# Attention scores from two 256-column products per head, with q stacked on the rows and k doubled by GpSimd

## The chip, the cores and the metric

The kernel runs on one core of one Trainium2 chip. The metric is device time in microseconds, from the launch of the one program to its end. In the profile PE is TensorE's matmul, PEld its weight load, DVE is VectorE, ACT ScalarE, POOL GpSimd and SP the engine that issues most DMAs.

## The reference

32 images of 192 channels and 64 x 64 pixels pass through two residual layers. The first normalises, makes q, k and v with a 1 x 1 convolution, adds 5 x 5 depthwise convolutions, and attends inside stripes of 64 x 4 pixels (256 tokens) with 4 heads of 48 channels. The second is a 55 x 55 depthwise convolution with a generated filter. The change touches the attention only:

```
q = im2cswin(conv2d(q, w_q5, b_q5, pad=2, groups=DIM) + cape)
k = im2cswin(conv2d(k, w_k5, b_k5, pad=2, groups=DIM) + cape)
vw = im2cswin(v)
q = q * SCALE
attn = jnp.einsum('whqd,whkd->whqk', q, k)
attn = jax.nn.softmax(attn, axis=-1)
out = jnp.einsum('whqk,whkd->whqd', attn, vw)
```

## The kernel before

Five stages run one after the other: the filter, the projection, the depthwise convolutions, the attention and the long convolution, with a small stage of statistics before the last. `attention_phase` (L741) works through 512 windows (16 for each of 32 images, 256 tokens each). There is no scheduler: each engine has a program written out by hand, and semaphores between them set the order.

A window's q and k are first copied together by GpSimd (`stage_qk`, L873), turned by TensorE so that channels lie on the 128 rows (`turn`, L945), and taken out of PSUM in two parts: an upper part in the type that TensorE multiplies at full rate, by ScalarE (`upper_q` L1042, `upper_k` L1045), and the rest of it by VectorE (`lower_q` L1112, `lower_k` L1117). Two heads share the rows, one on rows 0 to 63 (e = 0) and one on rows 64 to 127 (e = 1), `own(e)` in the code. The keys' tiles kz_hi and kz_lo have a plane for each head e that is zero on the other head's rows, so a product with q over all 128 rows gives the scores of both heads side by side in 512 columns. A unit u (0 to 3) is one pair of heads and one half of the 256 queries; `score` (L949) makes it of three products:

```
pe.matmul(out, q_hi[p][:, queries], keys(kz_hi), start=True, stop=False)
pe.matmul(out, q_lo[p][:, queries], keys(kz_hi), start=False, stop=False)
m = pe.matmul(out, q_hi[p][:, queries], keys(kz_lo), start=False, stop=True)
```

VectorE takes the maximum (`rowmax`, L1106), ScalarE the exponential (`exps`, L1066), TensorE turns the probabilities (`turn_probs`, L969), VectorE and ScalarE copy them (`take_probs`, L1123 and L1052), TensorE multiplies them with v (`weigh`, L985, in two halves of a window), ScalarE copies the output (`take_out`, L1060), TensorE turns it back (`turn_back`, L997), VectorE divides by the sum (`scale`, L1130 and L1133), and GpSimd adds it to the sum of input and cape (`finish`, L902).

TensorE's order in window n is: score(n, 2), turn_probs(n, 0), weigh(n-1, 1), score(n, 3), turn_probs(n, 1), turn_back(n-1, 1), turn(n+2), score(n+1, 0), turn_probs(n, 2), weigh(n, 0), score(n+1, 1), turn_probs(n, 3), turn_back(n, 0). So the first two scores of a window are made in the window before.

GpSimd's order in turn w is: `stage_qk(w+2)`, `stage_v(w+1)` (L883), `sum_cx(w+1)` (L890), `finish(w-1)`. The tiles of v are two, so `stage_v(w+1)` waits (semaphore pv) until both halves of `weigh` of window w-1 are done. `finish(w-1)` waits for VectorE's `scale` of that window. The SP queue only loads and stores whole half images; the change does not touch it.

Of the kernel before, what the change touches and what calls it, by code (L numbers as in the profile page):

```python
# [22 lines left out]
P = 128  # L23
# [717 lines left out]
def attention_phase(nc, a, qkv, qkc, x1, stats):  # L741
# [5 lines left out]
    with ExitStack() as ctx:  # L747
# [15 lines left out]
        q_hi = [sb(f"c_q_hi{i}", [P, 2 * TOKENS], F32R) for i in range(2)]  # L763
        q_lo = [sb(f"c_q_lo{i}", [P, 2 * TOKENS], F32R) for i in range(2)]
# [23 lines left out]
        (id_landed, cleared, qk_staged, v_staged, cx_summed, x1_made, turned, turned_hi, turned_lo, scores,  # L788
         maxed, expd, probs_turned, pv, out_sb, backed, inverted, scaled, bn_done) = (sem("c_" + n) for n in (
             "id_landed", "cleared", "qk_staged", "v_staged", "cx_summed", "x1_made", "turned", "turned_hi",  # L790
# [61 lines left out]
        def _(pool):  # L852
            for p in range(2):
                pool.memset(qk[p][:, :, :, :], 0.0).then_inc(cleared, 1)
                pool.memset(vs[p][:, :, :, :], 1.0).then_inc(cleared, 1)
                pool.memset(kz_hi[p][:, :, :, :].bitcast(F32), 0.0).then_inc(cleared, 1)
# [4 lines left out]
            pool.wait_ge(cleared, 8)  # L861
# [30 lines left out]

            def finish(i, w):

                h = w // HW
                if w % HW == 0:
                    pool.wait_ge(x1_stored[h], i * 16 + 16)
                    if not (isinstance(i, int) and i == 0):
                        pool.wait_ge(bn_done, i * 2 + (h - 1))
                pool.wait_ge(scaled, i * 16 + (w + 3))  # L900
                pool.wait_ge(cx_summed, i * 16 + (w + 1))
                pool.tensor_tensor(pair(x1t[h][:, :], w % HW),  # L902
                                   attn[w % 2][:, :].rearrange("p (b h d) -> p b h d", b=2, h=HEADS),
                                   pair(rcx[h][:, 0, :], w % HW), ALU.add).then_inc(x1_made, 1)
# [21 lines left out]
            sum_cx(0, 0)  # L926
            image(0, True, False)
# [6 lines left out]
        def _(pe):  # L934


            def turn(n, p):

                pe.wait_ge(qk_staged, n + 1)
                if not (isinstance(n, int) and n == 0):  # L940
                    pe.wait_ge(turned_lo, n * 3)
# [7 lines left out]
            def score(n, u, p):  # L949

                two, b = u // 2, u % 2
                if u == 0:
                    pe.wait_ge(turned_lo, n * 3 + 3)
                if not (isinstance(n, int) and n * 4 + u < 2):
                    pe.wait_ge(expd, n * 8 + 2 * (u - 1))
                out = ps_s[:, u % 2, :]
                queries = slice(two * TOKENS + b * P, two * TOKENS + (b + 1) * P)
                keys = lambda t: t[p][:, two, :, :].rearrange("p e t -> p (e t)")
                pe.matmul(out, q_hi[p][:, queries], keys(kz_hi), start=True, stop=False)
                pe.matmul(out, q_lo[p][:, queries], keys(kz_hi), start=False, stop=False)  # L960
                m = pe.matmul(out, q_hi[p][:, queries], keys(kz_lo), start=False, stop=True)  # L961
# [141 lines left out]
        def _(dve):  # L1103
# [5 lines left out]
            def lower_q(n, p):  # L1109

                dve.wait_ge(turned_hi, n * 3 + 1)
                dve.scalar_tensor_tensor(q_lo[p][:, :], ps_t[:, 0, :], SCALE, q_hi[p][:, :].bitcast(F32),  # L1112
                                         ALU.mult, ALU.subtract).then_inc(turned_lo, 1)

            def lower_k(n, p, e):
                dve.wait_ge(turned_hi, n * 3 + (2 + e))
# [459 lines left out]
```

## Time and profile before

| what | value |
|---|---|
| median of 3 runs | 13,784.93 us (13,774.96 to 13,785.68) |
| the profiled execution, its own time | 13,782.02 us |
| its span | 13,780.3 us, 1.7 us less than its time |
| TensorE matmul busy over the span | 96% |
| VectorE, ScalarE, GpSimd busy over the span | 81%, 60%, 36% |
| mean granted clock of TensorE | 0.990 |

The busy shares are averages over stages with different limits. The rows below take the attention alone. A line of the timeline gives start, duration, engine, line of the code and operation, what it writes and reads, and in brackets how long its engine had been idle and who ended that. A weight load runs beside the matmul before it, and matmul records overlap their neighbours, so the distance between the starts of matmuls, not the duration, is their cost.

### The profile page before, as it was taken

The page shows a single profiled execution, that of the slowest core. Times are in us where ns is not written, and L with a number is a line of the kernel's source. Part 1 is how long each engine was busy: PE and PEld are TensorE (multiplying, and loading weights), DVE is VectorE, ACT ScalarE, POOL GpSimd, SP SyncE. Part 2 cuts the span into 40 slices and gives each one's busy share as a digit, 9 for nine tenths or more (in the row PEclk, how much of TensorE's full clock was granted, in tenths as well). Part 3 has the DMA queues.
Part 4 walks back from the last instruction along what each step waited for, and adds up shares of the span by engine and source line. Part 5 has one row for each costly group of instructions (what it writes and reads, how often), then busy time and mean ns, then how long its engine had stood idle before and what let it go on. Part 6 is the DMA issues. An engine that isn't in the chain of part 4 may idle for free. (4 is left out here: it accounts for less than half of the span.)

```text
span 13780.3 us, 232173 instructions
## 1 busy us (share of the span) xinstructions
PE 13293.6 (96%) x75776; PEld 11022.1 (80%) x75776; DVE 11159.9 (81%) x14321; ACT 8256.3 (60%) x10990; POOL 4977.2 (36%) x4380
## 2 busy tenths in 40 slices
PE   6999989999999899999999999969999999999999
PEld 5999967777777677777777777759999999999999
DVE  5666656666666688888888888879999999999999
ACT  4777733333333577777777777735555555555555
POOL 1111122222222466666666666623333333333332
PEclk9999999999999999999999999989999999999999
DMA  5999888888887555555555555444444444544443
GB/s 157 256 255 257 243 264 262 261 261 260 261 261 254 143 141 140 142 139 142 141 140 138 140 139 139 116 116 126 127 129 114 127 126 127 129 115 127 126 127 90
DMA packets 1788987, 2327.31 MB, mean 169 GB/s; under 512 B 43522, under 2 KB 1544898, under 8 KB 1739074
## 3 DMA queue, kind: packets, MB, share of 16 engines
q1 hardware_dynamic: 1702658, 1839.83, 44.5%
q0 software_dynamic: 86016, 484.84, 15.9%
q14 instruction: 302, 2.47, 0.1%
q8 instruction: 11, 0.18, 0.0%
HBM read 1507.09 MB, written 817.40 MB: 169 GB/s over the span
## 5 line engine op out<-in xcount | busy, mean ns | idle before, releaser
L77 PE MATMUL e_ps<-e_xh,e_th 128*128 128x480 f32 (+7 forms) x8640 | 2947.7, 341 | 70.1 <-DVE e_xl L1459 69.7
L79 PE MATMUL e_ps<-e_xh,e_tl 128*128 128x480 f32 (+7 forms) x8640 | 2955.2, 342 | 0.0
L78 PE MATMUL e_ps<-e_xl,e_th 128*128 128x480 f32 (+7 forms) x8640 | 2948.3, 341 | 0.0
L1106 DVE TENSOR_REDUCE c_nmax<-c_ps_s 128x2 f32<-128x512 f32 x2048 | 1407.0, 687 | 764.5 <-PE c_ps_s L961 710.8
L1066 ACT ACTIVATE c_prob<-c_ps_s,c_nmax 128x256 f32<-128x256 f32 x4096 | 1717.6, 472 | 407.8 <-DVE c_nmax L1106 380.9
L1397 POOL TENSOR_TENSOR e_g<-e_t 128x3777 f32<-128x3777 f32 x192 | 1246.1, 6490 | 1433.4 <-DVE e_xl L1459 1410.4
L77 PEld LDWEIGHTS e_ps<-e_xh,e_th 128*128 128x128 f32 x8640 | 1621.7, 188 | 158.3 <-DVE e_xl L1459 73.9
L78 PEld LDWEIGHTS e_ps<-e_xl,e_th 128*128 128x128 f32 x8640 | 1623.9, 188 | 86.7
L79 PEld LDWEIGHTS e_ps<-e_xh,e_tl 128*128 128x128 f32 x8640 | 1622.4, 188 | 80.6
L1429 ACT ACTIVATE e_th<-e_g 128x1920 fp32r<-128x1920 f32 x384 | 1581.5, 4118 | 7.3 <-PE e_ps L79 3.7
L674 ACT ACTIVATE b_th<-b_t 128x384 fp32r<-128x384 f32 x576 | 522.7, 907 | 1716.5 <-PE b_ps L79 1675.0
L77 PE MATMUL b_ps<-b_xh,b_th 128*128 128x512 f32 x3456 | 1484.9, 430 | 50.7 <-DVE b_xl L689 50.7
L1456 DVE TENSOR_TENSOR e_tl<-e_g,e_th 128x1920 fp32r<-128x1920 f32 x384 | 1521.6, 3962 | 9.2 <-ACT e_th L1429 5.1
L79 PE MATMUL b_ps<-b_xh,b_tl 128*128 128x512 f32 x3456 | 1491.7, 432 | 0.0
L78 PE MATMUL b_ps<-b_xl,b_th 128*128 128x512 f32 x3456 | 1488.1, 431 | 0.0
L654 POOL DMA_DIRECT2D b_t<-in_w x1152 | 595.1, 517 | 2142.7 <-DVE b_tl L686 2040.0
L969 PEld LDWEIGHTS c_ps_p<-c_ident,c_prob 128*128 128x128 f32 x8192 | 1018.1, 140 | 282.6 <-issue 0.8
L969 PE MATMUL c_ps_p<-c_ident,c_prob 128*128 128x128 f32 x8192 | 1225.7, 272 | 0.0
L1429 ACT ACTIVATE e_th<-e_t 128x1920 fp32r<-128x1920 f32 x192 | 783.4, 4080 | 721.6 <-PE e_ps L79 669.0
L467 ACT ACTIVATE a_tok<-a_ps 128x576 f32<-128x576 f32 x832 | 956.5, 1191 | 398.4 <-PE a_ps L525 374.2
L902 POOL TENSOR_TENSOR c_x1t<-c_attn,c_rcx 128x384 f32<-128x384 f32 x512 | 624.1, 1219 | 1431.3 <-DVE c_attn L1133 1425.9
L985 PE MATMUL c_ps_w<-c_probT,c_v 128*64 128x256 f32 x8192 | 1110.0, 392 | 0.6 <-issue 0.3
(151 smaller groups left out, 27677.7 us busy)
## 6 DMA issues: line engine op xcount, KB each, us to landing
e_t<-kpad POOLq DMA_DIRECT2D x384, 944.8 KB, 10.6
b_t<-in_w POOLq DMA_DIRECT2D x1152, 96.0 KB, 5.8
q<-a_tok SPq DMA_DIRECT2D x32, 3072.0 KB, 17.0
k<-a_tok SPq DMA_DIRECT2D x64, 1536.0 KB, 10.1
v<-a_tok SPq DMA_DIRECT2D x32, 3072.0 KB, 20.0
b_raw_v<-v SPq DMA_DIRECT2D x24, 4096.0 KB, 29.3
b_raw_q<-q SPq DMA_DIRECT2D x24, 4096.0 KB, 17.6
b_raw_k<-k SPq DMA_DIRECT2D x24, 4096.0 KB, 31.8
```

Of the source, the lines that this page charges most:

```text
L77: pe.matmul(out, w_hi, x_hi, start=start, stop=False)
L78: pe.matmul(out, w_hi, x_lo, start=False, stop=False)
L79: return pe.matmul(out, w_lo, x_hi, start=False, stop=stop)
L467: act.activation(place(k), product(k), ACT.Copy).then_inc(prod_free[slot(k)], 1)
L902: pool.tensor_tensor(pair(x1t[h][:, :], w % HW), attn[w % 2][:, :].rearrange("p (b h d) -> p b h d", b=2, h=HEADS), pair(rcx[h][:, 0, :], ...
L969: m = pe.transpose(ps_p[:, u % 2, e * TOKENS + kb * P:e * TOKENS + (kb + 1) * P], prob[:, u, e, kb * P:(kb + 1) * P], ident[:, :])
L985: m = pe.matmul(ps_w[HP * e:HP * (e + 1), 0:TOKENS], vs[p][:, kb, 2 * two + e, :], probT[two][:, e, kb, :, :].rearrange("p b t -> p (b t)" ...
L1066: act.activation(prob[:, h, b, :], ps_s[:, h % 2, b * TOKENS:(b + 1) * TOKENS], ACT.Exp, bias=nmax[:, h, b:b + 1]).then_inc(expd, 1)
L1106: dve.tensor_reduce(nmax[:, h, :], ps_s[:, h % 2, :].rearrange("p (b t) -> p b t", b=2), AX.X, ALU.max, negate=True).then_inc(maxed, 1)
L1397: pool.tensor_tensor(g[:, :], t[p][:, 0:TL55 - PW], t[p][:, PW:TL55], ALU.subtract).then_inc(g_made, 1)
L1429: act.activation(taps(th[s][:, :]), matrices(p, s), ACT.Copy).then_inc(hi, 1)
L1456: dve.tensor_tensor(taps(tl[s][:, :]), matrices(j % 2, s), taps(th[s][:, :].bitcast(F32)), ALU.subtract).then_inc(lo, 1)
```

## The change

`score` makes a head's 256 columns from two products in place of a share in three of 512. The new tile qs has a plane for each head e: the upper part of that head's q stands on its own rows, `own(e)`, and the rest on the other head's rows, `own(1 - e)`. kz_hi now has the upper part of a head's keys on both halves of the rows, so one product over 128 rows sums upper times upper and rest times upper; the second product, with kz_lo (still zero on the other head's rows), adds upper times rest. `upper_q` and `lower_q` each become two instructions of 64 rows. The copy of kz_hi from one half of the rows to the other is made by GpSimd (`double`), between `sum_cx` and `finish`; TensorE waits for it (semaphore doubled) before the first score of a window. The clearing of kz_hi at the start is gone.

```diff
+            def double(i, w):
+                pool.wait_ge(cx_summed, i * 16 + (w + 1))
+                for e in range(2):
+                    pool.wait_ge(turned_hi, i * 64 + (4 * w + 3 + e))
+                    if e:
+                        pool.wait_ge(doubled, i * 32 + (2 * w + 1))
+                    pool.sem_inc(passed, 1)
+                    pool.tensor_copy(kz_hi[w % 2][own(1 - e), :, e, :], kz_hi[w % 2][own(e), :, e, :]).then_inc(doubled, 1)
+                pool.wait_ge(doubled, i * 32 + (2 * w + 2))
...
                     if w + 1 < 2 * HW:
                         stage_v(i, w + 1)
                         sum_cx(i, w + 1)
+                        double(i, w + 1)
...
                 if u == 0:
-                    pe.wait_ge(turned_lo, n * 3 + 3)
+                    pe.wait_ge(turned_lo, n * 4 + 4)
+                    pe.wait_ge(doubled, n * 2 + 2)
...
-                pe.matmul(out, q_hi[p][:, queries], keys(kz_hi), start=True, stop=False)
-                pe.matmul(out, q_lo[p][:, queries], keys(kz_hi), start=False, stop=False)
-                m = pe.matmul(out, q_hi[p][:, queries], keys(kz_lo), start=False, stop=True)
+                for e in range(2):
+                    out = ps_s[:, u % 2, e * TOKENS:(e + 1) * TOKENS]
+                    pe.matmul(out, qs[p][:, e, queries], kz_hi[p][:, two, e, :], start=True, stop=False)
+                    m = pe.matmul(out, qs[p][:, e, queries], kz_lo[p][:, two, e, :], start=False, stop=True)
...
-                act.activation(q_hi[p][:, :], ps_t[:, 0, :], ACT.Copy, scale=SCALE).then_inc(turned_hi, 1)
+                for e in range(2):
+                    act.activation(qs[p][own(e), e, :], ps_t[own(e), 0, :], ACT.Copy, scale=SCALE).then_inc(turned_hi, 1)
...
-                dve.wait_ge(turned_hi, n * 3 + 1)
-                dve.scalar_tensor_tensor(q_lo[p][:, :], ps_t[:, 0, :], SCALE, q_hi[p][:, :].bitcast(F32),
-                                         ALU.mult, ALU.subtract).then_inc(turned_lo, 1)
+                for e in range(2):
+                    dve.wait_ge(turned_hi, n * 4 + (1 + e))
+                    dve.scalar_tensor_tensor(qs[p][own(1 - e), e, :], ps_t[own(e), 0, :], SCALE,
+                                             qs[p][own(e), e, :].bitcast(F32), ALU.mult, ALU.subtract).then_inc(turned_lo, 1)
```

GpSimd's queue in the loop over images, one turn of `image`, before: the copies of q and k (L873), of v (L883), `sum_cx` (L890) and `finish` (L902), with the semaphores that each waits for.

```order
L873 COPY c_qk1<-c_rqk0 128x8x48 [waits c_turned]
L873 COPY c_qk1<-c_rqk0 128x8x48
L881 REGISTER_ALU
L883 COPY c_v0<-c_rv0 128x8x48 [waits c_pv]
L890 TENSOR_TENSOR c_rcx0<-c_rcx0 128x2x192
L900 REGISTER_ALU
L902 TENSOR_TENSOR c_x1t0<-c_attn0,c_rcx0 128x2x192 [waits c_cx_summed,c_scaled]
```

The same turn after the change (line numbers of the changed kernel: L872 is `stage_qk`, L882 `stage_v`, L889 `sum_cx`, L900 the doubling, L912 `finish`).

```order
L872 COPY c_qk0<-c_rqk1 128x8x48 [waits c_turned]
L872 COPY c_qk0<-c_rqk1 128x8x48
L882 COPY c_v1<-c_rv1 128x8x48 [waits c_pv]
L889 TENSOR_TENSOR c_rcx1<-c_rcx1 128x2x192
L894 REGISTER_ALU
L896 REGISTER_ALU [waits c_cx_summed]
L900 COPY c_kz_hi1<-c_kz_hi1 64x2x256 [waits c_turned_hi]
L896 REGISTER_ALU
L898 REGISTER_ALU [waits c_turned_hi]
L900 COPY c_kz_hi1<-c_kz_hi1 64x2x256 [waits c_doubled]
L901 REGISTER_ALU
L912 TENSOR_TENSOR c_x1t0<-c_attn1,c_rcx0 128x2x192 [waits c_cx_summed,c_scaled,c_doubled]
```

The two copies stand behind the copy of v and `sum_cx`, and ahead of `finish`; the wait on pv stays ahead of them all.

TensorE's queue in the loop, from the first score of the next window to the first half of `weigh`, before (L955 and L965 set up waits):

```order
L953 REGISTER_ALU
L955 ISA [waits c_turned_lo]
L959 MATMUL c_ps_s<-c_kz_hi0,c_q_hi0 128x512 [waits c_expd]
L960 MATMUL c_ps_s<-c_kz_hi0,c_q_lo0 128x512
L961 MATMUL c_ps_s<-c_kz_lo0,c_q_hi0 128x512
L965 REGISTER_ALU
L966 REGISTER_ALU [waits c_expd]
L969 MATMUL c_ps_p<-c_ident,c_prob 128x128 [waits c_probs_sb0]
L969 MATMUL c_ps_p<-c_ident,c_prob 128x128 x3
L985 MATMUL c_ps_w<-c_probT0,c_v1 64x256 [waits c_probs_sb1,c_out_sb,c_probs_sb0,c_v_staged]
```

The same place after (L973 and L974 are the products, L982 `turn_probs`, L998 `weigh`):

```order
L966 REGISTER_ALU
L967 ISA [waits c_turned_lo]
L969 ISA [waits c_doubled]
L973 MATMUL c_ps_s<-c_kz_hi0,c_qs0 128x256 [waits c_expd]
L974 MATMUL c_ps_s<-c_kz_lo0,c_qs0 128x256
L973 MATMUL c_ps_s<-c_kz_hi0,c_qs0 128x256
L974 MATMUL c_ps_s<-c_kz_lo0,c_qs0 128x256
L978 REGISTER_ALU
L982 MATMUL c_ps_p<-c_ident,c_prob 128x128 [waits c_probs_sb0,c_expd]
L982 MATMUL c_ps_p<-c_ident,c_prob 128x128 x3
L998 MATMUL c_ps_w<-c_probT0,c_v1 64x256 [waits c_probs_sb1,c_out_sb,c_probs_sb0,c_v_staged]
```

The wait on the doubling stands ahead of the first product, and so ahead of `turn_probs` and `weigh` behind it.

## Rows read from the trace of the kernel before

**Rows 1.** Stretches: length, busy PE, PEld, DVE, ACT, POOL, granted clock, DMA, GB/s.

```profile
4590.00:4600.00 10.00, 4.47 (x20) 3.84 (x19) 3.10 (x5) 2.68 (x6) 5.46 (x6) 0.67 0.94 245
...
6000.00:7000.00 1000.00, 992.15 (x6550) 719.80 (x6549) 820.45 (x1757) 759.80 (x1755) 606.89 (x586) 1.00 0.53 137
```

**Rows 2.** The maxima: count, ns min/median/max, first and last start.

```profile
L1106 DVE TENSOR_REDUCE c_nmax<-c_ps_s x2048: 670/691/694, 4585.4 to 8964.4; 128x2 f32<-128x512 f32 x187
```

**Rows 3.** Timeline of one window: start us, us, engine, line, operation, idle before.

```profile
6502.12 0.86 POOL L883 COPY c_v<-c_rv 128x384 f32<-128x384 f32 x1 [0.41 <-issue]
...
6502.95 1.58 POOL L890 TENSOR_TENSOR c_rcx<-c_rcx 128x384 f32<-128x384 f32 x1
...
6504.22 0.19 PEld L959 LDWEIGHTS c_ps_s<-c_kz_hi,c_q_hi 128*128 128x128 f32 x1
...
6505.22 0.69 DVE L1106 TENSOR_REDUCE c_nmax<-c_ps_s 128x2 f32<-128x512 f32 x1 [1.16 <-PE c_ps_s L961]
...
6506.66 0.56 DVE L1133 TENSOR_TENSOR c_attn<-c_ps_o,c_rden 128x384 f32<-128x384 f32 x1
...
6507.16 0.37 ACT L1060 ACTIVATE c_outT<-c_ps_w 128x256 f32<-128x256 f32 x1
6507.30 1.22 POOL L902 TENSOR_TENSOR c_x1t<-c_attn,c_rcx 128x384 f32<-128x384 f32 x1 [2.77 <-DVE c_attn L1133]
...
6507.71 0.25 PEld L997 LDWEIGHTS c_ps_o<-c_ident,c_outT 128*128 128x128 f32 x2
...
6508.43 1.65 POOL L873 COPY c_qk<-c_rqk 128x384 f32<-128x384 f32 x2
...
6509.53 1.08 PE L985 MATMUL c_ps_w<-c_probT,c_v 128*64 128x256 f32 x8
...
6510.79 0.86 POOL L883 COPY c_v<-c_rv 128x384 f32<-128x384 f32 x1 [0.71 <-PE c_ps_w L985]
...
6511.59 1.56 POOL L890 TENSOR_TENSOR c_rcx<-c_rcx 128x384 f32<-128x384 f32 x1
```

**Rows 4.** Timeline of the last stage, TensorE's matmuls, same columns.

```profile
10035.28 0.29 PE L77 MATMUL e_ps<-e_xh,e_th 128*128 128x288 f32 x1
...
10036.08 0.39 PE L77 MATMUL e_ps<-e_xh,e_th 128*128 128x512 f32 x1
...
10036.77 0.37 PE L77 MATMUL e_ps<-e_xh,e_th 128*128 128x480 f32 x1
```

**Rows 5.** The same stretch, weight loads.

```profile
10035.28 0.19 PEld L78 LDWEIGHTS e_ps<-e_xl,e_th 128*128 128x128 f32 x1
10035.42 0.19 PEld L79 LDWEIGHTS e_ps<-e_xh,e_tl 128*128 128x128 f32 x1
```

**Rows 6.** Groups by line, 6,000 to 7,000 us: shapes, count | busy us, mean ns.

```profile
L1117 DVE TENSOR_TENSOR c_kz_lo<-c_ps_t,c_kz_hi 64x512 fp32r<-64x512 f32 x234 | 159.8, 683 | 3.6
...
L1045 ACT ACTIVATE c_kz_hi<-c_ps_t 64x512 fp32r<-64x512 f32 x234 | 137.6, 588 | 2.9
```

**Rows 7.** GpSimd's copy in the projection: ns min/median/max, first and last start.

```profile
L336 POOL CAST a_rest_hi<-a_rest_both x64: 3885/3908/3914, 166.5 to 1701.9; 64x2048 fp32r<-64x2048 f32 x64
```

**Rows 8.** GpSimd's groups by line, whole span: count | busy us, mean ns.

```profile
L873 POOL COPY c_qk<-c_rqk 128x384 f32<-128x384 f32 x1024 | 839.4, 856 | 13.3 <-DMA c_rqk<-k_conv 13.3
...
L856 POOL MEMSET c_kz_hi<- 128x1024 f32 x2 | 1.9, 948 | 0.0
...
L855 POOL MEMSET c_v<- 128x512 f32 x2 | 1.0, 520 | 0.0
```

**Rows 9.** Timeline of TensorE at the stage's start, after a wait.

```profile
4597.59 1.97 PE L945 MATMUL c_ps_t<-c_ident,c_qk 128*128 128x128 f32 x8 [5.53 <-POOL c_qk L873]
...
4599.78 0.63 PE L960 MATMUL c_ps_s<-c_kz_hi,c_q_lo 128*128 128x512 f32 x1
4600.21 0.63 PE L961 MATMUL c_ps_s<-c_kz_lo,c_q_hi 128*128 128x512 f32 x1
...
4601.58 1.08 PE L985 MATMUL c_ps_w<-c_probT,c_v 128*64 128x256 f32 x8
```

More of the change, by code:

```diff
@@ L755, in attention_phase @@
         vs = [sb(f"c_v{i}", [P, 2, HEADS, HP]) for i in range(2)]
-        q_hi = [sb(f"c_q_hi{i}", [P, 2 * TOKENS], F32R) for i in range(2)]
-        q_lo = [sb(f"c_q_lo{i}", [P, 2 * TOKENS], F32R) for i in range(2)]
+        qs = [sb(f"c_qs{i}", [P, 2, 2 * TOKENS], F32R) for i in range(2)]
         kz_hi = [sb(f"c_kz_hi{i}", [P, 2, 2, TOKENS], F32R) for i in range(2)]
@@ L787, in attention_phase @@
         probs_sb = [sem(f"c_probs_sb{i}") for i in range(2)]
-        (id_landed, cleared, qk_staged, v_staged, cx_summed, x1_made, turned, turned_hi, turned_lo, scores,
+        (id_landed, cleared, doubled, qk_staged, v_staged, cx_summed, x1_made, turned, turned_hi, turned_lo, scores,
          maxed, expd, probs_turned, pv, out_sb, backed, inverted, scaled, bn_done) = (sem("c_" + n) for n in (
-             "id_landed", "cleared", "qk_staged", "v_staged", "cx_summed", "x1_made", "turned", "turned_hi",
+             "id_landed", "cleared", "doubled", "qk_staged", "v_staged", "cx_summed", "x1_made", "turned", "turned_hi",
              "turned_lo", "scores", "maxed", "expd", "probs_turned", "pv", "out_sb", "backed", "inverted", "scaled", "bn_done"))
@@ L855, in _ @@
                 pool.memset(vs[p][:, :, :, :], 1.0).then_inc(cleared, 1)
-                pool.memset(kz_hi[p][:, :, :, :].bitcast(F32), 0.0).then_inc(cleared, 1)
                 pool.memset(kz_lo[p][:, :, :, :].bitcast(F32), 0.0).then_inc(cleared, 1)
@@ L860, in _ @@
             pool.sem_inc(x1_made, 2)
-            pool.wait_ge(cleared, 8)
+            pool.wait_ge(cleared, 6)
             def stage_qk(i, w):
@@ L917, in image @@
                         sum_cx(i + 1, 0)
+                        double(i + 1, 0)
                     if w:
@@ L926, in _ @@
             sum_cx(0, 0)
+            double(0, 0)
             image(0, True, False)
@@ L940, in turn @@
                 if not (isinstance(n, int) and n == 0):
-                    pe.wait_ge(turned_lo, n * 3)
+                    pe.wait_ge(turned_lo, n * 4)
                 for s in range(2):
@@ L952, in score @@
                 if u == 0:
-                    pe.wait_ge(turned_lo, n * 3 + 3)
+                    pe.wait_ge(turned_lo, n * 4 + 4)
+                    pe.wait_ge(doubled, n * 2 + 2)
                 if not (isinstance(n, int) and n * 4 + u < 2):
                     pe.wait_ge(expd, n * 8 + 2 * (u - 1))
-                out = ps_s[:, u % 2, :]
                 queries = slice(two * TOKENS + b * P, two * TOKENS + (b + 1) * P)
-                keys = lambda t: t[p][:, two, :, :].rearrange("p e t -> p (e t)")
-                pe.matmul(out, q_hi[p][:, queries], keys(kz_hi), start=True, stop=False)
-                pe.matmul(out, q_lo[p][:, queries], keys(kz_hi), start=False, stop=False)
-                m = pe.matmul(out, q_hi[p][:, queries], keys(kz_lo), start=False, stop=True)
+                for e in range(2):
+                    out = ps_s[:, u % 2, e * TOKENS:(e + 1) * TOKENS]
+                    pe.matmul(out, qs[p][:, e, queries], kz_hi[p][:, two, e, :], start=True, stop=False)
+                    m = pe.matmul(out, qs[p][:, e, queries], kz_lo[p][:, two, e, :], start=False, stop=True)
                 m.then_inc(scores, 1)
@@ L1109, in lower_q @@
             def lower_q(n, p):
-                dve.wait_ge(turned_hi, n * 3 + 1)
-                dve.scalar_tensor_tensor(q_lo[p][:, :], ps_t[:, 0, :], SCALE, q_hi[p][:, :].bitcast(F32),
-                                         ALU.mult, ALU.subtract).then_inc(turned_lo, 1)
+                for e in range(2):
+                    dve.wait_ge(turned_hi, n * 4 + (1 + e))
+                    dve.scalar_tensor_tensor(qs[p][own(1 - e), e, :], ps_t[own(e), 0, :], SCALE,
+                                             qs[p][own(e), e, :].bitcast(F32), ALU.mult, ALU.subtract).then_inc(turned_lo, 1)
             def lower_k(n, p, e):
-                dve.wait_ge(turned_hi, n * 3 + (2 + e))
+                dve.wait_ge(turned_hi, n * 4 + (3 + e))
                 dve.tensor_tensor(kz_lo[p][own(e), :, e, :], ps_t[own(e), 1, :].rearrange("p (a t) -> p a t", a=2),
```

## The prediction

> **What bounds the kernel now.** The change touches one of the five stages, the attention, which the profile's 40 slices place between about 4,580 and 8,970 us. The first reading is the busy time by engine inside it, since the page's averages mix stages with different limits: in 1,000 us of steady state TensorE works 992, VectorE 820, ScalarE 760, GpSimd 607, at a granted clock of 1.00 [rows 1]. So TensorE sets the pace, at 8.55 us for a window: the maxima of the scores, four to a window, begin at 4585.4 and end their series at 8964.4, 2,048 of them, and 4,379 / 512 = 8.55 [rows 2].
>
> The second reading is the timeline of one window, because TensorE's queue is one fixed order and what matters is who it meets there. Call D the moment at which it starts the first score of the next window (weight load of L959 at 6504.22 [rows 3]). From there it goes to the second half of `weigh` (L985 at 6509.53, over at 6510.61), that is D + 6.39. GpSimd starts `stage_v` 0.18 later (L883 at 6510.79) and `sum_cx` behind it. One window earlier the same two ended at 6502.95 + 1.58 = 6504.53 [rows 3], 0.31 after TensorE had begun the first score at 6504.22. Today nobody minds: what they make is wanted much later. GpSimd then idles 2.77 us before `finish` (L902 at 6507.30 [rows 3]). This hole looks large enough for two copies; the question is whether it lies early enough.
>
> **What the change does to TensorE's own work.** A head's score was three products of 512 columns and becomes four of 256. In the last stage, which runs the same type of matmul back to back, three of 512 columns take 10036.08 to 10036.77, 0.23 each, and six of 288 columns take 10035.28 to 10036.08, 0.133 each [rows 4]. A straight line through both gives 0.119 at 256 columns. So a score goes from 3 x 0.23 = 0.69 to 4 x 0.119 = 0.476 us, 0.214 less, 0.86 less for the four of a window. The other end: each product brings its own weight load, and a load lasts 0.19 by its row; if loads set the pitch, a score would take 4 x 0.19 = 0.76, a loss of 0.07. But at 288 columns loads start 0.14 apart although each lasts 0.19 [rows 5], so they overlap; I take 0.119.
>
> **What it adds elsewhere.** `upper_q` becomes two activations of 64 rows and 512 columns in place of one of 128, and `lower_q` two instructions of VectorE likewise. The rows of that size, which the kernel has for k, take 588 and 683 ns [rows 6]; with the one of today no cheaper than a half, this adds at most 0.59 us per window on ScalarE, which works 6.5 of 8.55, and 0.68 on VectorE, 7.0 + 0.7 = 7.7 per window [rows 1], under any period that is forecast below. ScalarE's two stand behind `turn`, ahead of the wait described next. Both lie beside other work and cost nothing as long as the period stays above 7.7. Dropping the clearing of kz_hi saves about 2 us once.
>
> **The doubling.** GpSimd gets two copies of 64 rows x 512 columns per window, each behind a wait, in the place between `sum_cx` and `finish`. No such copy is in the trace. The nearest row is the projection's copy of 64 rows x 2,048 columns to the same type, 3,908 ns; by its code every second one goes from the upper to the lower rows, and none stands out (the fastest is 3,885, the slowest 3,914 [rows 7]). The two clearings of 512 and 1,024 columns, 520 and 948 ns [rows 8], give a fixed part of 2 x 520 - 948 = 92 ns. So one copy is 92 + (3,908 - 92) / 4 = 1,046 ns. Bounds: the clearing itself, 0.52, which reads nothing; and the strided copy of L873, 856 ns for 384 columns [rows 8], scaled to 512, 1.14. I take 1.05, since the projection's copy has the same rows, type and inner layout. Each wait costs about 0.1: `finish` begins 0.08 after the result that it waits for (6506.66 + 0.56 to 6507.30 [rows 3]). With one ahead of each copy and one on TensorE the doubling is 0.3 + 2 x 1.05 = 2.39 us.
>
> **Where it lies.** TensorE now waits for both copies at D, and everything in its queue stands behind that wait: the score, then `turn_probs`, `weigh`, the second score and so on. But GpSimd gets to the copies only after `stage_v`, which waits for the second half of `weigh` of the window before. This closes a ring with one window per turn: first score, `weigh`, `stage_v`, `sum_cx`, two copies, first score. Its length:
> - D to the end of `weigh`: 6.39 today. Three scores lie in it. The saving of the second is lost, because behind it `turn_back` (L997 at 6507.71) waits for ScalarE's copy of the output (L1060, 6507.16 + 0.37 [rows 3]), which hangs on the first score alone. Two count: 6.39 - 2 x 0.214 = 5.96.
> - to `stage_v`: 0.18.
> - `stage_v` and `sum_cx`: 2.41 from 6502.12 to 6504.53, 2.36 one window later [rows 3]: 2.38.
> - the doubling: 2.39.
>
> Together 10.91 us against 8.55. A second ring runs beside it: first score, maximum (L1106 at 6505.22), the scaling on VectorE, `finish` (6507.30), `stage_qk` (6508.43 with 1.65, so 6510.08 [rows 3]), then `stage_v`. It would reach `stage_v` at D + 5.86 - 0.21 = 5.65, half a microsecond before the first ring's 5.96 + 0.18 = 6.14, so it does not set the pace, but it takes over if `weigh` comes earlier. Cutting only the first ring would thus gain at most 0.5. 512 windows x 2.36 = 1,208 us. The profiled execution took 13,782.0 (span 13,780.3, 1.7 around it), 3 under the median of the runs; 13,785 + 1,208 = **14,993**.
>
> The Trainium skill (GPSIMD Engine Reference, 4.1 Engine selection) calls one-input work on this engine "roughly line-rate". At the 1.2 GHz that its section 1 lists, an estimate from the page is 512 / 1.2 = 0.43 us a copy, a ring of 9.67 and 14,358; the row of 3,908 ns for 2,048 columns, 1.9 ns each, speaks against it.
>
> **The rivals.**
> *Cheap copies.* If the copy streams like the clearing does, 0.52 each, the ring is 10.91 - 2 x 0.53 = 9.85, and the time 13,785 + 512 x 1.30 = 14,451. For it: rows are contiguous, unlike L873's. Against: the row of the projection is contiguous too and costs 1.9 ns a column. The page's sentence above belongs to this rival.
> *The clock falls.* TensorE would idle 10.91 - (8.48 - 0.86) = 3.3 us of each window, most of it in one piece. At the stage's start it idled 5.53 us and came back at half rate, 1.2 of 2.4 GHz (the granted clock of those 10 us is 0.67 [rows 1]): matmuls of 512 columns from 4599.78 on last 0.63 in place of 0.39 (10036.08 [rows 4]) and follow at 0.43, until the `weigh` at 4601.58 takes its usual 1.08 [rows 9]. That is 4 us at half rate, 2 us lost. In every window it gives up to 13,785 + 512 x 4.36 = 16,017; in one window of four 15,249. Against it: the gap is shorter than the one in the row. The Trainium skill (TensorE: Matmul & The Clock Gate, HAM oscillation) tells of loops in which a wait in every turn brings the array back at half rate; no run here yet shows such a loop.
> *Weight loads set the pitch.* Scores of 0.76 then lengthen the ring by 2 x 0.284: 11.48, 15,285. In this case the change does not shorten TensorE's work at all. The loads that overlap [rows 5] speak against it.
> *The hole hides it, and the kernel gets faster.* If both copies were done whenever TensorE gets to the first score, TensorE would stay the bound and save 0.86 per window: 512 x 0.86 = 440, so 13,345. It decides at 6504.22 on the timeline: the copies would have to end before, 2.7 us earlier than `sum_cx` (6504.53) and 2.39 of doubling allow. Only if `stage_v` no longer had to wait for `weigh`, or the copies stood ahead of it in GpSimd's queue, would that be; neither is in the order of the code.
>
> **How the numbers follow.** Forecast 0.62; cheap copies 0.10; clock 0.15, a third of it mild; weight loads 0.07; faster 0.06. The copy's upper bound gives a ring of 11.09 and 15,085; three waits at 0.05 more, 77 on top. The range 14,430 to 15,400 holds the forecast with its bounds, cheap copies, weight loads and the mild clock, 0.84. About 0.2% (28 us) is what a measurement can tell from no change: faster by more 0.06, within 0.01, slower 0.93.
>
> **What would show it.** Right: TensorE's first product of a window waits for GpSimd's copy in every window, about 2.5 to 3 us, and the maxima follow each other so that a window takes 10.9; the copies last about 1.05 and start right behind `sum_cx`, which starts behind the `stage_v` that `weigh` releases; TensorE's busy share in the stage falls to about 70% while 256-column products follow at 0.12. Wrong: copies near 0.5 or above 1.2; a granted clock under 1 in the stage; VectorE, not TensorE or GpSimd, without idle time; or no wait on the doubling at all, which would refute the ring.

## The result, and the profile after

| what | before | after |
|---|---|---|
| median of the runs | 13,785.31 us (13,774.96 to 13,786.19) | 14,723.06 us (14,690.92 to 14,731.15) |
| ratio, 95% interval | 1 | 1.068 (1.066 to 1.070) |
| profiled execution, span | 13,780.3 us | 14,689.2 us |
| a window of the attention | 8.55 us | 10.33 us |

The change makes the kernel 938 us slower; 14,993 was forecast. Line numbers in this section are those of the changed kernel. The same stretch as in [rows 1] (length, busy PE, PEld, DVE, ACT, POOL, granted clock, DMA, GB/s):

```profile
6000.00:7000.00 1000.00, 825.78 (x5764) 594.73 (x5760) 764.19 (x1537) 686.82 (x1537) 609.79 (x673) 0.96 0.45 115
```

No engine is near full now. TensorE falls from 992 to 826, and its clock from 1.00 to 0.96. Its two largest waits in this stretch (us in total, times, longest):

```profile
PE c_ps_o L1010 <- ACT c_outT L1074: 68.2, 90, 3.1
PE c_ps_s L973 <- POOL c_kz_hi L900: 64.8, 77, 1.9
```

The maxima (against [rows 2]) and the new copies, each with count, ns min/median/max and first and last start:

```profile
L1120 DVE TENSOR_REDUCE c_nmax<-c_ps_s x2048: 670/692/695, 4589.8 to 9878.6; 128x2 f32<-128x512 f32 x187
```

```profile
L900 POOL CAST c_kz_hi<-c_kz_hi x1024: 604/610/612, 4587.1 to 9870.2; 64x512 fp32r<-64x512 f32 x171
```

(9,878.6 - 4,589.8) / 512 = 10.33 us a window. A copy takes 0.61, not the forecast 1.05. One turn on the timeline, against [rows 3]:

```profile
6513.93 0.38 PE L973 MATMUL c_ps_s<-c_kz_hi,c_qs 128*128 128x256 f32 x1 [0.96 <-POOL c_kz_hi L900]
...
6514.71 0.69 DVE L1120 TENSOR_REDUCE c_nmax<-c_ps_s 128x2 f32<-128x512 f32 x1 [2.38 <-PE c_ps_s L974]
...
6518.76 1.08 PE L998 MATMUL c_ps_w<-c_probT,c_v 128*64 128x256 f32 x8
...
6520.02 0.86 POOL L882 COPY c_v<-c_rv 128x384 f32<-128x384 f32 x1 [0.30 <-PE c_ps_w L998]
...
6520.85 1.55 POOL L889 TENSOR_TENSOR c_rcx<-c_rcx 128x384 f32<-128x384 f32 x1
...
6522.65 0.60 POOL L900 CAST c_kz_hi<-c_kz_hi 64x512 fp32r<-64x512 f32 x1 [0.24 <-POOL c_rcx L889]
...
6523.42 0.61 POOL L900 CAST c_kz_hi<-c_kz_hi 64x512 fp32r<-64x512 f32 x1 [0.17 <-POOL c_kz_hi L900]
...
6524.16 0.38 PE L973 MATMUL c_ps_s<-c_kz_hi,c_qs 128*128 128x256 f32 x1 [1.29 <-POOL c_kz_hi L900]
```

Read it as a ring that comes back to where it began. First score to the end of `weigh`: 6513.93 to 6519.84, 5.91. To `stage_v`: 0.18. `stage_v` and `sum_cx`: 6520.02 to 6522.40, 2.38. Doubling, up to TensorE's next first product: 6522.40 to 6524.16, 1.76. Together 10.23 us, with TensorE released by the copy at both ends. The next turn is the same ring, but shorter:

```profile
6528.64 1.08 PE L998 MATMUL c_ps_w<-c_probT,c_v 128*64 128x256 f32 x8
...
6534.05 0.38 PE L973 MATMUL c_ps_s<-c_kz_hi,c_qs 128*128 128x256 f32 x1 [0.37 <-POOL c_kz_hi L900]
```

`weigh` is over at 6529.72, 5.56 after the first score at 6524.16, and the whole turn takes 9.89. TensorE's loop holds two windows, and where it turns, one score starts 0.31 us late without a wait that the profile shows (at 6517.65), so longer and shorter turns alternate. Measured between the second copies, ordinary windows take 10.20 or 9.86, 10.05 on average; the mean of 10.33 has longer windows in it (below, under the filled gap).

### The profile page after: what moved, and what is told of

Its sections match the earlier page's. It is cut to its first block and busy times, and to the rows that moved or that the text cites. A ratio compares the mean times of both kernels' runs of the same rounds, so it can differ in the third digit from the quotient of the medians.

```text
span 14689.2 us, 240030 instructions
## 1 busy us (share of the span) xinstructions
PE 13309.3 (91%) x77824; PEld 11012.6 (75%) x77824; DVE 11642.8 (79%) x14833; ACT 8586.1 (58%) x11502; POOL 5569.0 (38%) x5402
## 5 line engine op out<-in xcount | busy, mean ns | idle before, releaser
L973 PE MATMUL c_ps_s<-c_kz_hi,c_qs 128*128 128x256 f32 x4096 | 1287.9, 336 | 452.5 <-POOL c_kz_hi L900 343.4
L973 PEld LDWEIGHTS c_ps_s<-c_kz_hi,c_qs 128*128 128x128 f32 x4096 | 784.3, 191 | 1053.5 <-ACT c_prob L1080 765.5
L912 POOL TENSOR_TENSOR c_x1t<-c_attn,c_rcx 128x384 f32<-128x384 f32 x512 | 624.7, 1220 | 1676.1 <-DVE c_attn L1148 1676.1
L982 PE MATMUL c_ps_p<-c_ident,c_prob 128*128 128x128 f32 x8192 | 1258.1, 277 | 0.0
```

The lines of the kernel that those rows point to most:

```text
L912: pool.tensor_tensor(pair(x1t[h][:, :], w % HW), attn[w % 2][:, :].rearrange("p (b h d) -> p b h d", b=2, h=HEADS), pair(rcx[h][:, 0, :], ...
L973: pe.matmul(out, qs[p][:, e, queries], kz_hi[p][:, two, e, :], start=True, stop=False)
L982: m = pe.transpose(ps_p[:, u % 2, e * TOKENS + kb * P:e * TOKENS + (kb + 1) * P], prob[:, u, e, kb * P:(kb + 1) * P], ident[:, :])
```

## The experiments

The theory on record is that ring. The first experiments try it; the second group was made because the first came out otherwise than expected.

### The copies left out, or made for nobody

In the first kernel the copies and TensorE's wait for them are gone; in the second the copies go to a tile that nobody reads.

```diff
-                        double(i, w + 1)
...
-                    pe.wait_ge(doubled, n * 2 + 2)
```

> The two copies and TensorE's wait on them are left out, kz_hi is zero on the other head's rows as in the kernel before (so the product of the rest of q with the upper part of k is missing from the scores). Ring theory: TensorE's own saving alone, 0.86 us a window, 13,345 us. Rival (four weight loads, or the second instruction of upper_q and lower_q, eat the saving): 13,785 or more.

```diff
-                    pool.tensor_copy(kz_hi[w % 2][own(1 - e), :, e, :], kz_hi[w % 2][own(e), :, e, :]).then_inc(doubled, 1)
+                    pool.tensor_copy(spare[own(1 - e), :, :], kz_hi[w % 2][own(e), :, e, :]).then_inc(doubled, 1)
...
-                    pe.wait_ge(doubled, n * 2 + 2)
```

> The two copies run at the same place in GpSimd's queue but write into a spare tile, and TensorE does not wait for them (the same product is missing from the scores as without the copies). Ring theory: GpSimd's work is off the path, within 60 us of the run without copies, about 13,350. Rival (GpSimd is too full, whoever waits for the copies): close to the changed kernel, 14,500 to 14,720.

Measured: 14,172.47 us (1.029, 1.028 to 1.031) and 14,173.14 (1.029, 1.028 to 1.031). The second is as fast as the first, so it is TensorE's wait that costs, 1.068 against 1.029, some 530 us, and not GpSimd's work. The first breaks the forecast of what lies behind the ring: without any copy the kernel is still 403 us slower than before. The timeline without copies shows why:

```profile
6502.88 0.69 DVE L1117 TENSOR_REDUCE c_nmax<-c_ps_s 128x2 f32<-128x512 f32 x1 [0.94 <-PE c_ps_s L971]
...
6504.90 1.41 DVE L1124 SCALAR_TENSOR_TENSOR c_qs<-c_ps_t,c_qs 64x512 fp32r<-64x512 f32 x2
...
6509.07 1.40 DVE L1129 TENSOR_TENSOR c_kz_lo<-c_ps_t,c_kz_hi 64x512 fp32r<-64x512 f32 x2
6510.50 0.69 DVE L1117 TENSOR_REDUCE c_nmax<-c_ps_s 128x2 f32<-128x512 f32 x1
6510.53 1.10 PE L956 MATMUL c_ps_t<-c_ident,c_qk 128*128 128x128 f32 x8 [0.33 <-DVE c_kz_lo L1129]
...
6512.13 0.69 DVE L1117 TENSOR_REDUCE c_nmax<-c_ps_s 128x2 f32<-128x512 f32 x1 [0.94 <-PE c_ps_s L971]
```

From 6502.88 to the end of `lower_k` at 6510.47 VectorE works without a gap (7.59 us). It takes one more maximum, waits 0.94 for a score, and starts the same row 9.25 us later. The score that it waits for stands on TensorE behind `turn`, and `turn` waits for VectorE's last `lower_k`: a second ring, through VectorE.

### Was that ring there before?

The kernel before, its VectorE and the two operations of TensorE that close the ring, in a window like that one:

```profile
6599.92 0.69 DVE L1106 TENSOR_REDUCE c_nmax<-c_ps_s 128x2 f32<-128x512 f32 x1 [1.25 <-PE c_ps_s L961]
6600.53 0.68 DVE L1123 COPY c_probT<-c_ps_p 128x512 f32<-128x512 f32 x1
...
6601.83 0.68 DVE L1112 SCALAR_TENSOR_TENSOR c_q_lo<-c_ps_t,c_q_hi 128x512 fp32r<-128x512 f32 x1
...
6605.02 1.40 DVE L1117 TENSOR_TENSOR c_kz_lo<-c_ps_t,c_kz_hi 64x512 fp32r<-64x512 f32 x2
...
6606.47 1.09 PE L945 MATMUL c_ps_t<-c_ident,c_qk 128*128 128x128 f32 x8
...
6607.32 0.48 PE L959 MATMUL c_ps_s<-c_kz_hi,c_q_hi 128*128 128x512 f32 x1
...
6607.87 0.39 PE L961 MATMUL c_ps_s<-c_kz_lo,c_q_hi 128*128 128x512 f32 x1
...
6608.30 0.69 DVE L1106 TENSOR_REDUCE c_nmax<-c_ps_s 128x2 f32<-128x512 f32 x1 [1.16 <-PE c_ps_s L961]
```

VectorE runs from 6599.92 to 6606.42, 6.50; `turn` starts 0.05 later, the score follows, and 1.88 after `lower_k`'s end VectorE starts the next turn: 8.38, where the mean window is 8.55. `turn` shows no wait, because TensorE happens to arrive just then, so in the busy times TensorE looks like the bound alone. Three kernels that change one thing of the kernel before test it.

```diff
-                dve.scalar_tensor_tensor(q_lo[p][:, :], ps_t[:, 0, :], SCALE, q_hi[p][:, :].bitcast(F32),
-                                         ALU.mult, ALU.subtract).then_inc(turned_lo, 1)
+                for e in range(2):
+                    m = dve.scalar_tensor_tensor(q_lo[p][own(e), :], ps_t[own(e), 0, :], SCALE, q_hi[p][own(e), :].bitcast(F32),
+                                                 ALU.mult, ALU.subtract)
+                m.then_inc(turned_lo, 1)
```

> The kernel before, with the one instruction of VectorE that makes the lower part of q written as two of 64 rows; nothing else changes. If VectorE was as good as a bound of the kernel before (its chain of maxima, copies of probabilities, scaling and lower parts turns once in about 8.5 us), each window becomes longer by the second instruction, 0.68 us: 13,785 + 512 x 0.68 = 14,133, a range of 14,000 to 14,170. If TensorE alone set the pace and VectorE had the 1.5 us per window to spare that its busy time of 820 in 1,000 seems to leave, as the prediction took it, nothing changes: 13,785.

```diff
-                act.activation(q_hi[p][:, :], ps_t[:, 0, :], ACT.Copy, scale=SCALE).then_inc(turned_hi, 1)
+                for e in range(2):
+                    m = act.activation(q_hi[p][own(e), :], ps_t[own(e), 0, :], ACT.Copy, scale=SCALE)
+                m.then_inc(turned_hi, 1)
```

> The kernel before, with the one activation that makes the upper part of q written as two of 64 rows; nothing else changes. The second activation takes 0.59 us. If ScalarE lies beside the ring (its two pieces stand ahead of the lower parts, which VectorE takes late), nothing or little changes: 13,785, at most 13,850. If ScalarE, too, is in the chain that sets the window, each window gets up to 0.59 longer, 14,090, and then the second activation is part of what the kernel without copies lost.

```diff
-                pe.matmul(out, q_hi[p][:, queries], keys(kz_hi), start=True, stop=False)
-                pe.matmul(out, q_lo[p][:, queries], keys(kz_hi), start=False, stop=False)
-                m = pe.matmul(out, q_hi[p][:, queries], keys(kz_lo), start=False, stop=True)
+                for e in range(2):
+                    out = ps_s[:, u % 2, e * TOKENS:(e + 1) * TOKENS]
+                    pe.matmul(out, q_hi[p][:, queries], kz_hi[p][:, two, e, :], start=True, stop=False)
+                    m = pe.matmul(out, q_hi[p][:, queries], kz_lo[p][:, two, e, :], start=False, stop=True)
```

> The kernel before, with each score made of four products of 256 columns in place of three of 512, from the upper part of q and both parts of k; the lower part of q is still made but not used, so that the scores leave out its product. The work of the other engines is that of the kernel before: TensorE's saving by itself. If TensorE alone set the pace, the time falls by the whole saving, 0.86 us a window, to 13,345. If VectorE's chain of about 8.4 to 8.5 us stands right behind it, the time falls by 0.15 us a window at most, to 13,700 to 13,785, and the saving was never to be had in this kernel. If weight loads set the pitch of the short products, it rises by up to 0.28 us a window, to 13,930.

Measured: the split lower part 14,199.99 us (1.031, 1.029 to 1.033), 429 us or 0.84 a window for an instruction of 0.68, 30 us over the range given; the split upper part 13,779.98 (1.001, 1.000 to 1.002), no change; the products alone 13,584.98 (0.986, 0.985 to 0.988), 186 us or 0.36 a window, out of TensorE's 0.86. That is between the two theories. VectorE's allowed 0.15, about the distance of its ring, 8.38, from the mean window of 8.55; I had overlooked that one of the shorter scores lies in the ring as well. VectorE in the kernel with split lower part:

```profile
6498.92 0.69 DVE L1106 TENSOR_REDUCE c_nmax<-c_ps_s 128x2 f32<-128x512 f32 x1 [1.16 <-PE c_ps_s L961]
...
6500.83 1.38 DVE L1113 SCALAR_TENSOR_TENSOR c_q_lo<-c_ps_t,c_q_hi 64x512 fp32r<-64x512 f32 x2
...
6504.97 1.40 DVE L1119 TENSOR_TENSOR c_kz_lo<-c_ps_t,c_kz_hi 64x512 fp32r<-64x512 f32 x2
...
6508.24 0.69 DVE L1106 TENSOR_REDUCE c_nmax<-c_ps_s 128x2 f32<-128x512 f32 x1 [1.16 <-PE c_ps_s L961]
```

and in the kernel with the products alone:

```profile
6507.31 0.69 DVE L1105 TENSOR_REDUCE c_nmax<-c_ps_s 128x2 f32<-128x512 f32 x1 [0.94 <-PE c_ps_s L960]
...
6512.41 1.40 DVE L1116 TENSOR_TENSOR c_kz_lo<-c_ps_t,c_kz_hi 64x512 fp32r<-64x512 f32 x2
...
6515.47 0.69 DVE L1105 TENSOR_REDUCE c_nmax<-c_ps_s 128x2 f32<-128x512 f32 x1 [0.94 <-PE c_ps_s L960]
```

In the first VectorE's unbroken stretch grows from 6.50 to 7.45 and the rest stays: 9.32. In the second the stretch stays at 6.50 and the rest shrinks from 1.88 to 1.66: 8.16. So of the four shorter scores one lies in VectorE's ring, where it gives 0.22, and the second instruction of `lower_q` costs more there than that one gives. Together they make 8.38 + 0.94 - 0.22 = 9.10 of the 9.25 without copies; the rest is VectorE's stretch, 7.59 there against 7.45.

### The copies moved, doubled, and measured by themselves

The copies go ahead of `stage_v`, behind `stage_qk` in GpSimd's queue, and wait for the staged q and k in place of `sum_cx`.

```diff
+                        double(i, w + 1, last and w + 2 == 2 * HW)
                         stage_v(i, w + 1)
                         sum_cx(i, w + 1)
-                        double(i, w + 1)
```

> The changed kernel with GpSimd's two copies put ahead of the staging of v instead of behind the sum that follows it, and the wait for that sum replaced by one for the staged q and k. The copies then depend only on the upper parts of k, which ScalarE has ready about 2 us before TensorE wants the first score, and no longer on the last products of the window before. The ring theory with VectorE as the next bound says: TensorE's wait for the copies goes, and the time falls to that of the kernel without copies, about 14,170 us (a window of 9.3 us), but not below 13,785. The theory that only the ring of the copies stood in the way of TensorE's saving says 13,350 to 13,500. A theory by which the copies load the memory or the engine, wherever they stand, says no change, 14,720.

Measured: 14,162.02 us (1.029, 1.027 to 1.030), a window of 9.32. Same copies, same engine, 1.029 against 1.068, some 540 us less: the cost of the doubling is its place in the queue. What stays is VectorE's ring.

Each copy made twice:

```diff
-                    pool.tensor_copy(kz_hi[w % 2][own(1 - e), :, e, :], kz_hi[w % 2][own(e), :, e, :]).then_inc(doubled, 1)
+                    for k in range(2):
+                        if e or k:
+                            pool.wait_ge(doubled, i * 64 + (4 * w + 2 * e + k))
+                        pool.tensor_copy(kz_hi[w % 2][own(1 - e), :, e, :], kz_hi[w % 2][own(e), :, e, :]).then_inc(doubled, 1)
```

> Each of the two copies is made twice, one behind the other. A copy takes 0.61 us and 0.17 of wait ahead of it. Ring theory: every window grows by 2 x 0.78 = 1.56 us, 800 us in all, 15,520. Rival (GpSimd idles some 3 us a window, so more copies fit into the hole): within 100 us of 14,720.

Measured: 16,382.73 us (1.190, 1.188 to 1.192), some 1,680 us over the changed kernel by the ratios. Two more copies with their waits, 2 x (0.61 + 0.17) = 1.56 a window, make 800 of that. The rest is in the granted clock of the stretch:

```profile
6000.00:7000.00 1000.00, 744.17 (x4407) 550.71 (x4407) 588.56 (x1177) 528.63 (x1172) 559.38 (x660) 0.78 0.33 86
```

TensorE idles a quarter of the time, about 3.5 us of each window of 13.6, and its clock is 0.78 over the stretch, so for a good part of it at the lower of its two levels, 1.2 GHz. One turn on the timeline tells the two apart:

```profile
6514.21 0.38 PE L974 MATMUL c_ps_s<-c_kz_hi,c_qs 128*128 128x256 f32 x1 [3.31 <-POOL c_kz_hi L901]
...
6520.16 1.08 PE L999 MATMUL c_ps_w<-c_probT,c_v 128*64 128x256 f32 x8
...
6527.26 0.58 PE L974 MATMUL c_ps_s<-c_kz_hi,c_qs 128*128 128x256 f32 x1 [3.38 <-POOL c_kz_hi L901]
```

From the first score to the end of `weigh` are 7.03 us, where the changed kernel takes 5.56 or 5.91; the granted clock from 6,516 to 6,518 is 0.50. From the end of `sum_cx` (6523.84) to the next first score are 3.42, where it took 1.76. So here the doubling adds 1.66, as the ring says, and the path with the lower clock 1.1 to 1.5, which the expectation left out.

Copies of several sizes in a stage of their own ahead of the changed kernel, with VectorE idle, then beside additions of two tiles, then beside operations on one tile:

```diff
+                pool.tensor_copy(dst[0:HP, 0:n], src[HP * shift:HP * shift + HP, 0:n]).then_inc(copied, 1)
...
+                dve.tensor_tensor(two[2][:, :], two[0][:, :], two[1][:, :], ALU.add).then_inc(busy, 1)
...
+                dve.tensor_scalar(two[2][:, :], two[0][:, :], 1.0, 1.0, ALU.mult, ALU.add).then_inc(busy, 1)
```

> The changed kernel with a short stage ahead of it, in which GpSimd copies 64 rows of 256, 512, 1,024, 1,536 and 2,048 columns, each within its rows and across the halves, with VectorE idle; then 512, 512, 1,024, 2,048 columns while VectorE adds two tiles, and again while it runs one-input instructions. If length alone makes the projection's 2,048 columns cost 1.9 ns each: 2,048 columns take 3.9 us here too, with a step between 512 (0.61) and 2,048. If VectorE's use of the memory makes it: 2,048 columns take 0.09 + 2,048 x 1.01 = 2.2 us with VectorE idle and about 3.9 beside one of its two kinds of work.

With VectorE idle (shapes, count | busy, mean ns):

```profile
L1542 POOL CAST g_dst<-g_src 64x2048 fp32r<-64x2048 f32 x2 | 3.8, 1888 | 0.1
...
L1542 POOL CAST g_dst<-g_src 64x512 fp32r<-64x512 f32 x2 | 1.2, 608 | 0.1
```

beside the additions:

```profile
L1542 POOL CAST g_dst<-g_src 64x512 fp32r<-64x512 f32 x2 | 5.3, 2655 | 0.2 <-POOL g_dst L1542 0.2
L1542 POOL CAST g_dst<-g_src 64x2048 fp32r<-64x2048 f32 x1 | 3.8, 3834 | 0.1
```

beside the operations on one tile:

```profile
L1542 POOL CAST g_dst<-g_src 64x512 fp32r<-64x512 f32 x2 | 3.2, 1592 | 9.3 <-DVE g_two L1563 9.3
```

Alone, a copy is 0.18 us and 0.83 ns a column ((1,888 - 608) / 1,536). Beside the additions it is longer by 2.05 or 1.95 us whatever its size: it stands still for about one instruction of VectorE and then runs at its own rate. VectorE is held up as well: its addition beside the copy of 2,048 columns lasts 1.57 us longer than the one behind it, when the copies are over.

```profile
29.95 3.86 DVE L1563 TENSOR_TENSOR g_two<-g_two 128x2048 f32<-128x2048 f32 x1
33.84 2.29 DVE L1563 TENSOR_TENSOR g_two<-g_two 128x2048 f32<-128x2048 f32 x1
```

And this is what the row of the projection was, in the kernel before:

```profile
506.66 2.29 DVE L405 TENSOR_TENSOR a_rest_both<-a_x_rest,a_rest_both 64x2048 fp32r<-64x2048 f32 x1 [4.53 <-ACT a_rest_both L456]
...
506.80 3.90 POOL L336 CAST a_rest_hi<-a_rest_both 64x2048 fp32r<-64x2048 f32 x1 [32.18 <-ACT a_rest_both L456]
```

VectorE's addition of two tiles starts 0.14 us ahead of the copy; from its end at 508.95 to the copy's at 510.70 are 1.75 us, about the 1.89 of the copy alone. The Trainium skill (SBUF — State Buffer, Who interferes with whom) calls the ports that VectorE and GpSimd share an exclusive lock for a whole instruction, not a split of bandwidth; the constant 2 us agrees.

### A filled gap, and two attempts to get the saving

Four transposes that nobody reads, on TensorE behind `turn`, ahead of its wait for the copies:

```diff
+            def fill(p):
+                for b in range(2):
+                    for two in range(2):
+                        pe.transpose(ps_w[:, TOKENS + b * P:TOKENS + (b + 1) * P], qk[p][:, 0, b, two * P:(two + 1) * P], ident[:, :])
...
+                            fill(p)
```

> TensorE makes four more transposes behind turn, ahead of its wait on the doubling, into columns that nobody reads (about 0.55 us a window). Clock theory (one window in 13 takes 1.3 us longer, and the slow one at an image's start too, because TensorE's waits have brought it to 1.2 GHz): in an ordinary window the wait hides the four, and fewer windows run at half rate: 20 to 90 us faster than the changed kernel, granted clock of the stage above 0.97. Rival (the long windows have another cause, or the wait does not hide the four): no faster, or up to 0.55 x 512 = 280 slower.

Measured: 14,630.79 us (1.063, 1.061 to 1.064) against 1.068, some 70 us faster than the changed kernel by work added. Its granted clock in the stretch is 0.99, against 0.96. What that repairs, in the changed kernel (TensorE's timeline, then slices of 2 us with the columns of [rows 1]):

```profile
5229.83 0.47 PE L973 MATMUL c_ps_s<-c_kz_hi,c_qs 128*128 128x256 f32 x1 [0.69 <-POOL c_kz_hi L900]
5230.10 0.42 PE L974 MATMUL c_ps_s<-c_kz_lo,c_qs 128*128 128x256 f32 x1
...
5231.73 1.88 PE L998 MATMUL c_ps_w<-c_probT,c_v 128*64 128x256 f32 x8
```

```profile
5226.00:5228.00 2.00, 1.11 (x8) 0.63 (x7) 1.96 (x4) 1.66 (x5) 2.00 (x2) 1.00 0.00 0
5228.00:5230.00 2.00, 1.26 (x9) 1.03 (x10) 0.69 (x1) 1.25 (x3) 1.29 (x3) 0.99 0.00 0
5230.00:5232.00 2.00, 2.00 (x10) 1.67 (x12) 0.77 (x2) 0.94 (x3) 0.00 (x0) 0.50 0.00 0
```

After two slices in which TensorE worked 2.4 of 4 us it comes back at 0.50 of its clock, its products follow at 0.21 in place of 0.12, and `weigh` takes 1.88 in place of 1.08. This happens in 41 windows, one in twelve, which take 11.3 us; the 32 at the start of an image, with a granted clock of 0.82, take 13.0, and the others 10.05. With the four transposes 2 of the 41 are left: 39 x 1.27 = 50 of the 70 us.

The next two kernels follow from VectorE's ring. One has the copies ahead, as above, and puts `turn` behind the score that follows it, so that this score comes right behind `lower_k`; the other is the same move in the kernel before.

```diff
                         score(n + 1, u - 2, 1 - p)
+                    if u == 2 and ahead >= 2:
+                        turn(n + 2, p)
                     turn_probs(n, u)
...
-                        if ahead >= 2:
-                            turn(n + 2, p)
```

> The changed kernel with the copies ahead of the staging of v, and on TensorE the turning of q and k two windows on put behind the first score of the next window instead of ahead of it. In the run with the copies ahead, VectorE idled 0.94 us in each window of 9.25 and worked all the rest of it: it waited for that score, which stood behind 1.09 us of turning, which itself stood behind VectorE's last lower part of k. If the chain through VectorE is the bound, the score now follows the lower part directly and the idle time goes: a window of 8.3 to 8.6, 13,650 to 13,810. If the idle time only moves (VectorE then waits for ScalarE's upper parts of q, which the turning now releases later), 14,000 to 14,160. If TensorE's own chain sets the window, no change, 14,160.

> The kernel before with the same single move on TensorE: the turning of q and k two windows on behind the first score of the next window. TensorE works 992 of 1,000 us there and does the same work in another order, so if it is the bound as the prediction read it, nothing changes: 13,770. If VectorE's chain was tied with it, it gains what that chain waits for the score, but TensorE holds it at 8.48 us a window: 13,730 to 13,770. It is the control for the run above: only what that run gains beyond this one belongs to the changed products.

Measured: 14,229.26 us (1.033, 1.031 to 1.035), 67 us slower than with the copies ahead alone, and 13,762.12 (0.999, 0.998 to 1.000). My expectation fell: the wait for the score shrinks from 0.94 to 0.37, but `turn_probs` now stands behind `turn`, and VectorE waits for that:

```profile
6502.68 0.69 DVE L1123 TENSOR_REDUCE c_nmax<-c_ps_s 128x2 f32<-128x512 f32 x1 [0.37 <-PE c_ps_s L977]
...
6504.08 0.69 DVE L1141 COPY c_probT<-c_ps_p 128x512 f32<-128x512 f32 x1 [0.71 <-PE c_ps_p L985]
```

The last kernel takes the second instruction from VectorE: one `lower_q` of 128 rows into a tile of its own, and two transfers that carry its halves to the other rows; the copies stay ahead.

```diff
+            def move_q(n, p):
+                act.wait_ge(turned_lo, n * 3 + 1)
+                act.dma_start(qs[p][own(1), 0, :].bitcast(F32), q_lo[p][own(0), :].bitcast(F32)).then_inc(moved[p], 16)
+                act.dma_start(qs[p][own(0), 1, :].bitcast(F32), q_lo[p][own(1), :].bitcast(F32)).then_inc(moved[p], 16)
```

> A version meant to keep TensorE's saving: four products of 256 columns and doubled k as in the changed kernel, the copies ahead of the staging of v, and VectorE relieved of its second instruction per window. It makes the lower part of q for both heads in one instruction of 128 rows, as in the kernel before, and two transfers of 64 rows x 512 columns, issued by ScalarE, carry the halves to the other rows; they have about 5 us until the first score of that window. ScalarE still makes the upper part in two activations, which cost the kernel before nothing. If VectorE's load was what ate the saving, the window falls to that of the run that changed the products alone (13,585): 13,560 to 13,700, faster than both kernels. If the transfers arrive late (they share the queues' bandwidth with the loads of the image, which fill some 30 of every 73 us), TensorE waits for them in those windows, 13,800 to 14,300. If VectorE's load was not the reason, it stays at the 14,160 of the run with the copies ahead.

Measured: 14,768.03 us (1.073, 1.072 to 1.074), above every range given. The time from issue to landing of these transfers, and TensorE's wait for them from 4,600 to 8,900 us (us in total, times, longest):

```profile
DMA to landing us min/median/max: 2.2/2.3/11.7
```

```profile
PE c_ps_s L979 <- DMA c_qs<-c_q_lo: 475.1, 149, 6.1
```

From 6,500 to 6,520, with a DMA share of 0.11, TensorE does not wait for the transfers, which land in 2.3 us: first scores at 6508.26 and 6516.68, a window of 8.42. From 6,520 to 6,560, while the next half image is loaded (share 0.92), they land after 6.7 us in the median and up to 9.8, and TensorE waits. Over the whole stage these waits are 594 of the 1,006 us added. The granted clock falls too, to 0.92 from 6,000 to 7,000; what that adds was not measured apart. Of the full computation nothing here beats the kernel before by more than a measurement can tell. The products alone, which leave the lower part of q out, took 13,585 with VectorE's load as before.

## Why the prediction was right, and where it was not

**Direction and mechanism.** Slower was right, and the ring is the one that the prediction drew. Its terms on the longer turn after: 5.91 (forecast 5.96), 0.18 (0.18), 2.38 (2.38). The products follow at 0.12 (0.119) behind the first of a score, which stands 0.22 ahead; from a score to `turn_probs` are 0.58 in place of 0.78 (6607.32 to 6608.10 before), 0.20 saved where 0.214 was forecast. So weight loads do not set the pitch. Moving the copies ahead of `stage_v` takes the wait away, as the prediction named the condition.

**The term that was mis-sized: the doubling, "0.3 + 2 x 1.05 = 2.39 us".** Measured 1.76: two copies of 0.61, and waits of 0.24, 0.17 and 0.13, together 0.54 in place of 0.3. With the 0.05 of the first term the longer turn is 10.23 in place of 10.91; the shorter one, with 5.56 for 5.96, is 9.89. Ordinary windows thus take 10.05, 0.86 less than forecast. The 41 windows with half-rate work and the 32 longer ones at the starts of images, none of which the sum has, put 0.28 back: 10.33, and 14,723. That the total missed by 270 us only is in part luck, as the two errors have opposite signs. The size of the copy was wrong by the choice of row: [rows 7] had stood still for an instruction of VectorE, and the clearing of [rows 8], 0.52, was the nearer one. The Trainium skill (GPSIMD Engine Reference, 4.1 Engine selection) with its "roughly line-rate" was right on the slope: 0.83 ns a column is 1.2 columns per ns. The prediction set that sentence aside for the row.

**The step that failed: `lower_q` "cost nothing as long as the period stays above 7.7".** The 7.0 us of VectorE's busy time were taken as a bound of its own, with 1.5 to spare. But the idle time was nearly all one wait, for a score that itself waits for VectorE's last result. The ring through both engines took 8.38 of the 8.55 us already in the kernel before, and one more instruction made the window 9.38 on average (split lower part alone). In the changed kernel the ring of the copies, 9.9 to 10.2, covers this, which is why the total did not suffer.

**The signs named ahead.** The first product does wait for the copy, but 0.84 us in the mean of 77 waits, not "2.5 to 3", and TensorE is busy for 83%, not 70%. The ordinary ring is 0.86 shorter than forecast, and the idle time is not "most of it in one piece": as much of it goes to `turn_back`, which waits for ScalarE's copy of the output. Two signs of being wrong came as well: copies nearer 0.5 than 1.05, and a granted clock under 1.

**The rivals.** *The hole hides it, 13,345*: its condition was made true, and the time was 14,162, slower than before; "save 0.86 per window" was wrong even for the products alone (0.36). *Cheap copies, 14,451*: the right size of copy (0.52 against 0.61), with waits too small. *The clock falls*: true in part. Granted 0.96 in the stretch, half-rate work in one window of seven, some 70 us that filling takes back; not the one in four that it was priced at. The Trainium skill (TensorE: Matmul & The Clock Gate, HAM oscillation) describes loops that pay this in every turn: the kernel with doubled copies comes near to it, with 0.78, the changed kernel does not.

## What to carry to other kernels

An engine's idle time is only room if nothing that ends it depends on that engine's own last result: follow each wait back until it leaves the engine or comes round, before calling an added instruction free. A copy that is off the path costs by its place in a fixed queue, so ask first what stands ahead of it and what that waits for. And take an instruction's price from a row with the same neighbours: a duration in the profile can hold a wait for another engine's instruction.

## What was not expected of the hardware

- A GpSimd copy of 64 rows x 512 columns lasts 0.61 us alone, 1.59 beside one-input and 2.66 beside two-input work of VectorE, and an addition of VectorE lasts 3.86 in place of 2.29 beside a copy of 2,048 columns; the profile books all of it as busy.
- Work added to TensorE in a gap, four transposes a window, made the kernel some 70 us faster; the windows with half-rate work outside the starts of images fell from 41 to 2.
- A transfer of 128 KB that lands in 2.3 us on quiet queues took up to 11.7 beside loads of 1.5 MB.
